# Ternary fc weights by absolute value and sign on the scalar engine, and another split of the first loads over two queues

## The edit

The first half of fc is made ternary another way: the scalar engine takes absolute values (with sums) and signs, and the vector engine compares and multiplies. The second half's sum moves from the scalar to the vector engine. The loads of u, v, fast_b and gate go to the sync queue behind the first half of fc, followed at once by W1 and the biases; the second half of fc and w_proj go to the scalar engine's queue behind x. TensorE gets six extra products of ones ("warm"), whose result is not used. Steps change place in all three tables; in the tables full and last, which are not shown, they are the same steps, most moved by less than two slots.

```diff
 SLOTS = {
     "first": {
-        -38.3: [("stats", "A", 0, 0)],
-        -24.3: [("fetch", "A", 0, 0)],
-        -21.9: [("signs", "A", 0, 0)],
-        -21.3: [("signs", "A", 0, 1)],
-        -19.9: [("norm", "A", 0, 0)],
-        -18.9: [("factors", "A", 0, 0)],
-        -17.6: [("load", "A", 0, 0)],
-        -17.3: [("signs", "A", 0, 2), ("load", "A", 0, 1)],
-        -13.3: [("weights", "A", 0, 0)],
-        -12.3: [("load", "A", 1, 1), ("weights", "A", 0, 1)],
-        -8.6: [("factors", "A", 0, 1)],
-        -8.3: [("turn", "A", 0, 0)],
-        -7.9: [("load", "A", 1, 0), ("factors", "A", 0, 2)],
-        -7.3: [("signs", "A", 0, 3), ("weights", "A", 0, 2), ("split", "A", 0, 0)],
-        -6.3: [("z", "A", 0, 0)],
-        -5.6: [("weights", "A", 0, 3), ("split", "A", 0, 1), ("weights", "A", 0, 4)],
-        -5.3: [("weights", "A", 0, 5)],
-        -4.9: [("masks", "A", 0, 0)],
-        -3.3: [("weights", "A", 0, 6)],
-        -1.9: [("weights", "A", 0, 7)],
...
+        -37.3: [("stats", "A", 0, 0)],
+        -36.3: [("load", "A", 0, 1)],
+        -35.9: [("signs", "A", 0, 0), ("factors", "A", 0, 0)],
+        -34.6: [("factors", "A", 0, 1)],
+        -34.3: [("weights", "A", 0, 0)],
+        -33.3: [("weights", "A", 0, 1), ("norm", "A", 0, 0)],
+        -32.3: [("signs", "A", 0, 1)],
+        -29.3: [("signs", "A", 0, 2)],
+        -27.6: [("turn", "A", 0, 0)],
+        -26.6: [("warm", "A", 0, 6)],
+        -26.3: [("signs", "A", 0, 3)],
+        -22.6: [("factors", "A", 0, 2), ("split", "A", 0, 0)],
+        -16.3: [("weights", "A", 0, 2)],
+        -10.6: [("z", "A", 0, 0)],
+        -10.3: [("load", "A", 0, 0)],
+        -6.3: [("load", "A", 1, 1), ("weights", "A", 0, 3)],
+        -5.9: [("weights", "A", 0, 4)],
+        -3.6: [("masks", "A", 0, 0)],
+        -3.3: [("split", "A", 0, 1), ("weights", "A", 0, 5), ("stats", "A", 0, 1)],
+        0.4: [("fetch", "A", 0, 2), ("weights", "A", 0, 6)],
+        0.7: [("load", "A", 1, 0), ("weights", "A", 0, 7)],
...
@@ sync queue
-                    if s.name == "fetch" and s.number == 0:
-                        fetch(sp, ("fc1",))
-                    elif s.name == "fetch" and s.number == 1:
-                        fetch(sp, ("proj", "W1", "b1", "w2", "bc", "b2"))
-                    elif s.name == "fetch":
+                    if s.name == "fetch":
...
-            fetch(sp, ("fc0",))
+            fetch(sp, ("fc0", "u", "v", "fast_b", "gate", "W1", "b1", "w2", "bc", "b2"))
@@ scalar engine
-            fetch(act, ("u", "v", "fast_b", "gate"))
+            fetch(act, ("fc1", "proj"))
...
-                    if s.name == "signs" and s.number == 1:
-                        act.wait_ge(loaded["fc1"], 16)
-                        for t in range(HT // 2, HT):
-                            last = nc.scalar.activation(spare[:, t - HT // 2, :], fc_in[:, t, :], ACT.Abs,
+                    if s.name == "signs" and s.number == 0:
+                        act.wait_ge(loaded["fc0"], 16)
+                        for t in range(HT // 2):
+                            last = nc.scalar.activation(fc_mag[:, t, :], fc_in[:, t, :], ACT.Abs,
                                                         accum_out=fc_sum[:, t:t + 1])
-                        last.then_inc(sums_done, 1)
+                        last.then_inc(fc_summed, 1)
+                        act.wait_ge(fc_summed, 1)
+                        here = flat(fc_in[:, 0:HT // 2, :])
+                        nc.scalar.activation(here, here, ACT.Sign).then_inc(fc_signed, 1)
@@ vector engine
                         t0, t1 = n * HT // 2, (n + 1) * HT // 2
-                        dve.wait_ge(loaded[f"fc{n}"], 16)
                         if n == 0:
+                            dve.wait_ge(fc_summed, 1)
+                        else:
+                            dve.wait_ge(loaded["fc1"], 16)
                             then(nc.vector.tensor_reduce(fc_sum[:, t0:t1], fc_in[:, t0:t1, :], AX_X, ALU.add,
                                                          apply_absolute_value=True))
-                        else:
-                            dve.wait_ge(sums_done, 1)
...
+                        if n == 0:
+                            dve.wait_ge(fc_signed, 1)
+                            for t in range(t0, t1):
+                                last = nc.vector.scalar_tensor_tensor(fc_in[:, t, :], fc_mag[:, t, :],
+                                                                      fc_half[:, t:t + 1], fc_in[:, t, :],
+                                                                      ALU.is_gt, ALU.mult)
+                        else:
+                            for t in range(t0, t1):
+                                last = nc.vector.tensor_scalar(fc_below[:, t - t0, :], fc_in[:, t, :],
+                                                               fc_low[:, t:t + 1], None, ALU.is_lt)
...
@@ TensorE
+                    if s.name == "warm":
+                        pe.wait_ge(memset_done, 3)
+                        for _ in range(s.number):
+                            nc.tensor.matmul(bank[1][:, 0:P], ones[:, :], ones[:, :], start=True, stop=True)
```

More of the change, by code:

```diff
@@ L48 @@
-        -8.3: [("turn", "A", 0, 0)],
-        -7.9: [("load", "A", 1, 0), ("factors", "A", 0, 2)],
-        -7.3: [("signs", "A", 0, 3), ("weights", "A", 0, 2), ("split", "A", 0, 0)],
-        -6.3: [("z", "A", 0, 0)],
-        -5.6: [("weights", "A", 0, 3), ("split", "A", 0, 1), ("weights", "A", 0, 4)],
-        -5.3: [("weights", "A", 0, 5)],
-        -4.9: [("masks", "A", 0, 0)],
-        -3.3: [("weights", "A", 0, 6)],
-        -1.9: [("weights", "A", 0, 7)],
-        -0.6: [("stats", "A", 0, 1)],
@@ L58 @@
[L58 to L62, removed]
-        4.7: [("stats", "A", 1, 0)],
[L64 to L78, removed]
-        22.7: [("turn", "B", 0, 1)],
-        23.4: [("stats", "A", 2, 0)],
@@ L81 @@
[L81 to L84, removed]
[50 rows of a table added]
         27.1: [("crest", "B", 0, 0)],
         27.4: [("exp", "C", 0, 0), ("mix", "C", 0, 0)],
-        28.7: [("turn", "A", 2, 0), ("mix", "C", 0, 1)],
[2 rows of a table added]
         29.7: [("mix", "C", 0, 2)],
-        30.7: [("mix", "C", 0, 3)],
-        31.4: [("z", "A", 2, 0), ("mix", "C", 0, 4)],
[2 rows of a table added]
         32.1: [("mix", "C", 0, 5)],
@@ L94 @@
         34.1: [("total", "C", 0, 0)],
[L95 to L100, removed]
[7 rows of a table added]
         40.7: [("pool", "C", 0, 2)],
-        43.4: [("base", "C", 0, 3)],
-        44.7: [("pool", "C", 0, 3), ("gate", "C", 0, 2)],
-        47.4: [("gate", "C", 0, 3)],
[4 rows of a table added]
     },
     "full": {
-        -27.3: [("load", "A", 3, 1)],
[1 row of a table added]
@@ L108 @@
         -3.3: [("stats", "B", 1, 0)],
         -1.9: [("norm", "B", 1, 0)],
-        -0.9: [("stats", "A", 2, 1)],
-        0.4: [("turn", "B", 1, 0)],
-        1.1: [("norm", "A", 2, 1)],
[3 rows of a table added]
         2.4: [("hidden", "B", 1, 0, 0)],
[L114 to L118, removed]
-        8.4: [("hidden", "B", 1, 1, 0), ("hidden", "B", 1, 1, 1)],
@@ L120 @@
[L120 to L154, removed]
[16 rows of a table removed]
[9 rows of a table added]
         9.4: [("peak", "B", 1, 0)],
@@ L173 @@
         11.4: [("turn", "D", 0, 0)],
[9 rows of a table removed]
[28 rows of a table added]
+    },
+    "last": {
[24 rows of a table added]
         18.1: [("mix", "C", 1, 4)],
[1 row of a table removed]
[2 rows of a table added]
         20.1: [("mix", "C", 1, 6)],
@@ L310, in all_steps @@
             about = (phase, b, half)
-            if name in ("weights", "signs", "split", "factors", "masks", "fetch"):
+            if name in ("weights", "signs", "split", "factors", "masks", "fetch", "warm"):
                 out.append(Step(name, number=half))
@@ L442, in macaron @@
         Wc_in = X[3][1][:, :, :].rearrange("p (k n) d -> p k (n d)", k=KT)
-        fc_below, spare = (X[3][0], X[3][1]), hid
+        fc_mag, fc_below = X[3][0], X[3][1]
         bank = [ctx.enter_context(nc.psum_tensor(f"bank{n}", [P, 512], F32)) for n in range(8)]
@@ L459, in macaron @@
         sums_done, below_done, signs_done = sem("sums_done"), sem("below_done"), sem("signs_done")
+        fc_summed, fc_signed = sem("fc_summed"), sem("fc_signed")
         proj_signed, split_done, idle_done = sem("proj_signed"), sem("split_done"), sem("idle_done")
@@ L637, in do @@
                     elif s.name == "signs" and s.number == 3:
-                        act.wait_ge(sums_done, 2)
+                        act.wait_ge(sums_done, 1)
                         for t in range(KT):
@@ L733, in do @@
                         nc.vector.tensor_scalar(fc_half[:, t0:t1], fc_scale[:, t0:t1], 0.5, None, ALU.mult)
+                        nc.vector.reciprocal(fc_inv[:, t0:t1], fc_scale[:, t0:t1])
                         then(nc.vector.tensor_scalar(fc_low[:, t0:t1], fc_scale[:, t0:t1], -0.5, None, ALU.mult))
-                        for t in range(t0, t1):
```

(24 more changed lines are left out.)

## What the kernel has to compute

```python
def _bitlinear(x, w_latent):
    scale = clip(mean(abs(w_latent), axis=1), 1e-05, None)
    tern = clip(round(w_latent / scale), -1.0, 1.0)
    return x @ (tern * scale).T

def ffn(x):                       # x is layernormed; w_fc 1024x256, w_proj 256x1024
    h = _bitlinear(x, w_fc) + gate * (x @ v.T @ fast_b.T @ u.T)     # rank 16
    r = maximum(h, 0.0)
    return _bitlinear(r * r, w_proj)

def attn(x):                      # x is layernormed
    s = tanh(x @ W1.T + b1) @ w2.T + b2
    e = exp(s - max(s))
    ctx = cumsum(e * x) / cumsum(e)
    return tanh(concatenate((ctx, x)) @ Wc.T + bc)

x = x + 0.5 * ffn(layernorm(x))
x = x + attn(layernorm(x))
x = x + 0.5 * ffn(layernorm(x))
```

## The kernel as it stood

| what | value |
|---|---|
| time, median of 3 runs (lowest to highest) | 806.86 us (805.33 to 807.11) |
| the profiled execution: its own time; its span | 805.23 us; 803.1 us |
| busy share: TensorE, vector, scalar | 96%, 82%, 70% |
| granted TensorE clock, mean | 0.998 |
| TensorE's longest waits: for fast_b; for ffn, 8 times | 12.9 us; 3.7 us |
| writing V; from us to the end of u_nat, first half | 0.56 us; 1.24 us |
| z's four products at the start | one about every 0.43 us |
| fc transposes at 22.9 us; proj transposes at 25.5 us, 8 each | 1.91 us; 1.20 us |

### Its profile

How to read it: one execution, slowest core, us unless ns; L and a number is a source line. 1 busy time by engine, 2 the same in 40 slices (tenths; PEclk the granted TensorE clock), 3 DMA queues, 4 the chain that set the end, 5 groups by cost and what they waited for, 6 DMA issues and landing times.

```text
span 803.1 us, 13676 instructions
## 1 busy us (share of the span) xinstructions
PE 773.1 (96%) x4700; PEld 675.5 (84%) x4700; DVE 655.0 (82%) x1656; ACT 559.7 (70%) x1024; POOL 76.6 (10%) x105
## 2 busy tenths in 40 slices
PE   2999999999999999999999999999999999999996
PEld 2889988888888888988889888888888888887885
DVE  6778888977799768988599786997889789978844
ACT  3877755756877578775777666876677765847774
POOL 1001110010010101001011010200200010001000
PEclk9999999999999999999999999999999999999999
DMA  8030000000020000200002000100000000000001
GB/s 270 3 113 19 1 1 1 1 1 1 28 80 1 1 1 27 80 1 0 1 27 80 1 1 27 49 5 1 1 27 28 1 1 1 27 7 22 27 26 53
DMA packets 10916, 21.00 MB, mean 26 GB/s; under 512 B 2512, under 2 KB 4192, under 8 KB 10848
## 3 DMA queue, kind: packets, MB, share of 16 engines
q1 hardware_dynamic: 9216, 19.53, 6.9%
q10 hardware_dynamic: 1632, 0.61, 0.4%
HBM read 11.75 MB, written 8.39 MB: 25 GB/s over the span
## 4 chain that ended last, share of the span: by engine, by line
PE 80%; DVE 9%; ACT 4%; issue 3%; DMA 2%; SPq 0%; DVEq 0%; ACTq 0%
PE bank L1036 25%; PE bank L1021 25%; PE bank L1070 11%; PE bank L1025 6%; PE bank L1055 5%; PE bank L998 4%; PE bank L1009 3%; DVE r2l L850 2%; ACT r2h L675 2%; DMA proj_in<-in_L_ffn_w_proj_dram 2%; DVE fc_in L951 1%; ACT sq L677 1%; DVE ffn L858 1%; PE bank L990 1%; DVE bn L818 1%
## 5 line engine op out<-in xcount | busy, mean ns | idle before, releaser
L1036 PE MATMUL bank<-projT,r2h 128*128 128x256 f32 x1024 | 257.5, 285 | 5.4 <-DVE ffn L858 3.7
L850 DVE TENSOR_TENSOR r2l<-sq,r2h 128x512 fp32r<-128x512 f32 x256 | 174.4, 686 | 101.4 <-ACT sq L677 100.7
L668 ACT ACTIVATE r<-bank,fc_scale 128x512 f32<-128x512 f32 x256 | 176.3, 689 | 112.5 <-PE bank L1025 112.1
L1036 PE MATMUL bank<-projT,r2l 128*128 128x256 f32 x1024 | 253.2, 279 | 0.0
L1036 PEld LDWEIGHTS bank<-projT,r2h 128*128 128x128 f32 x1024 | 192.3, 188 | 23.1 <-DVE r2l L850 11.6
L1021 PE MATMUL bank<-xh,fcT 128*128 128x512 f32 x512 | 204.6, 400 | 0.7 <-DVE hid L879 0.5
L1021 PE MATMUL bank<-xl,fcT 128*128 128x512 f32 x512 | 202.0, 395 | 0.0
L1036 PEld LDWEIGHTS bank<-projT,r2l 128*128 128x128 f32 x1024 | 192.3, 188 | 8.3
L677 ACT ACTIVATE sq<-r 128x512 f32<-128x512 f32 x256 | 160.3, 626 | 3.7 <-DVE r2l L850 3.7
L675 ACT ACTIVATE r2h<-r 128x512 fp32r<-128x512 f32 x256 | 160.6, 627 | 0.0
L1021 PEld LDWEIGHTS bank<-xh,fcT 128*128 128x128 f32 x512 | 96.1, 188 | 14.4 <-DVE hid L879 0.7
(11 more groups left out here) (116 smaller groups left out, 947.9 us busy)
## 6 DMA issues: line engine op xcount, KB each, us to landing
out_dram<-X SPq DMA_DIRECT2D x32, 256.0 KB, 2.2
X<-in_L_attn_x_dram SPq DMA_DIRECT2D x15, 512.0 KB, 5.4
fc_in<-in_L_ffn_w_fc_dram SPq DMA_DIRECT2D x2, 512.0 KB, 7.5
proj_in<-in_L_ffn_w_proj_dram SPq DMA_DIRECT2D x1, 1024.0 KB, 12.4
X<-in_L_attn_x_dram ACTq DMA_DIRECT2D x1, 512.0 KB, 5.3
X<-in_L_attn_Wc_dram SPq DMA_DIRECT2D x1, 512.0 KB, 5.5
W_in<-in_L_attn_W_dram SPq DMA_DIRECT2D x1, 256.0 KB, 12.4
b1b<-in_L_attn_b_dram SPq DMA_DIRECT2D x1, 128.0 KB, 12.1
```

The costliest lines, as they stand in the source:

```text
L668: nc.scalar.activation(r[t % 3][:, :], work[s.bank][:, :], ACT.Relu, scale=fc_scale[:, s.j:s.j + 1]).then_inc(relu_done, 1)
L850: nc.vector.tensor_tensor(r2l[t % R2][:, :], sq[t % 2][:, :], r2h[t % R2][:, :].bitcast(F32), ALU.subtract).then_inc(r2l_done, 1)
L1036: last = nc.tensor.matmul(acc[c // 2][:, (c % 2) * D:(c % 2 + 1) * D], half[t % R2][:, c * P:(c + 1) * P], projT[:, s.j, :], start=(s.j == ...
```

## Forecast, written ahead of the run

TensorE, busy 96% of the span, was taken as bound at the start by the chain x, transposes, low half, z: 3.0 us later, about 1.5 back, net 1.5 slower, the rest 0 plus or minus 1; 808.0 us, 804.8 to 810.8.

## Measured

The edit hardly moved the run time (-0.18%).

The kernel after takes 805.25 us (median of 17 runs, 804.64 to 805.56); the kernel before, timed beside it, takes 806.79 us (17 runs, 805.33 to 807.11). The ratio is 0.9982 with a 95% interval of 0.9975 to 0.9989: 1.5 us faster, 0.2%. The forecast was 808.0 us, slower.

What follows compares the result with a forecast made beforehand.

Steps and rivals of the forecast that it cites:

- I expect gate to land about as before: Start of the kernel: gate lands about as before, behind u and fast_b on the other queue; no gain counted.
- net of 1.5 us: Start of the kernel: low half of x 3.0 us later, about 1.5 us back from TensorE's clock, so 1.5 us slower.
- the cost at the start: Ahead of the first up product: the change makes the start 1.5 us slower.
- the other side: Whole kernel: about 804.5 us if gate and fast_b land 2 us earlier and waits shorten; faster by over 0.2%, chance 0.28.
- second condition: Rest of the kernel: retimed tables take 1 to 2 us out of the waits for ffn and the low halves.
- less competition once w_proj is through: Sync queue at the start: it meets less competition after w_proj, given as why gate and fast_b might land 2 us earlier.
- the vector engine's order: Vector engine at the start: V, u, norm, second half of fc, then low half of x, ending at 24.4 us, 3.0 later.
- TensorE's full clock for z and the transposes of fc: TensorE at the start: warming products bring its clock to the full level there, giving back about 1.5 us.
- The retimed tables: Rest of the kernel: reordered tables worth 0, plus or minus 1 us; ffn, the longest cause of waiting, is 3.7 us in all.
- the old chain: Before the change: chain to z ran through w_proj, landed at 16.37 us; vector engine stood at proj_sum; low half ended 21.4.

## Looking back

### Why the prediction was wrong

**The main cause.** The change is faster because of its new loads, and by less than they bring, because its new order of work costs time. Single edits on one chip show it. With the new loads alone, the kernel before took 802.79 us against 806.49: 3.7 us faster. With everything except the products of ones it took 806.24 us, so the rest of the change gives 3.45 us back. The products of ones bring 1.0 us again (805.27 us with them, taken with the old tables for the rest of the kernel). Without them the change was level with the kernel before (ratio 0.9997, 0.9988 to 1.0007).

The traces show what the loads do. fast_b is a kilobyte read in single elements, and the product that makes V waits for it. On the scalar engine's queue, behind x and u, it let that product start at 12.9 or 13.0 us in two traces and at 17.1, 17.2 and 17.5 us in three; on the sync queue, behind the first half of fc and u, at 12.1 to 12.9 us in all six. When it is late in the kernel before, the scalar engine's pass over w_proj stands behind V's input, the vector engine waits 1.51 us for that pass, and the low half of x (its rounding remainder, which the first products wait for) ends at 23.7 us and not at 21.4. In the kernel after, it ends at 23.4 to 23.5 us, so there the early landing is spent almost wholly on the new order. The new loads alone did more than steady the landing: against the trace of before whose landing was early too, their first product of "down" (the first use of w_proj) starts 2.5 us earlier, at 30.07 and not at 32.53 us. The vector engine no longer waits 1.16 us for the pass over w_proj, and eight transposes of fc take 1.12 us and not 1.91. How the 3.7 us divide between fast_b, w_proj and TensorE's pace was not measured one by one.

**The step that failed: "I expect gate to land about as before."** With it the forecast put the new loads of u, v, fast_b and gate at nothing, when with w_proj's they are worth 3.7 us. "Before" was one execution, and an untypical one: it had the early landing and took 805.23 us, below all 17 timed runs, whose median was 806.8. The forecast then took the landing of this fast execution and the time of the typical one, and added a cost to the latter: 808.0 is 1.1 more than 806.9. (The forecast's own net of 1.5 us would give 808.4; no reason stands for the difference.) Another execution of the kernel before, of 806.13 us, has fast_b at 17.12 us. The error of 2.75 us comes to about 1.6 from this baseline, 0.8 from the cost at the start (the first down product came 0.3 us later than in the trace of before, not 1.1) and 0.3 from what lies behind that product. The sign could be doubted from the times alone: the profiled execution was 1.6 us below the median.

The forecast did name the other side, faster if gate and fast_b land 2 us earlier, at 804.5 us, with the chance of 0.28 that it gave to over 0.2% faster. Against the execution of 806.13 us they land 4.5 us earlier (12.62 us). But its second condition, shorter waits for ffn from the retimed tables, did not come, and its reason, less competition once w_proj is through, was not tested. That the time came so near to 804.5 us is in part luck. The median moved by just under 0.2%, for which it had given 0.32.

**Right in mechanism, too large in size: the vector engine's order.** The forecast said that V, u, norm and the second half of fc, now behind fast_b, bring the low half of x to 24.4 us, 3.0 later. It ended at 23.54, 2.1 later, as V's input came at 14.32 and not 14.75, and the small operations and V, u and the passes took 9.2 us and not 9.7. That this order is a cost two runs show. With the old loads put back into the kernel after, which happened to land early (12.96 us), it was 1.15 us slower than the kernel before beside it (805.81 against 804.66 us, ratio 1.0014, 1.0000 to 1.0028); the forecast had said 1.5 for the start. And with the second half of fc and norm put ahead of V, so that they fill the 2.75 us of idle time, and the products of ones taken out, it took 802.75 us, 1.9 less than the kernel before on that chip. Its first down product started at 30.41 us, against 34.05 with the order of the change and no products of ones, and 32.87 in the kernel after.

**Right in mechanism: the products of ones.** The forecast gave TensorE's full clock for z and the transposes of fc 1.5 us. Taking the products of ones out of the kernel after cost 1.0 us (806.24 against 805.27) and brought back a scatter of 1.6 us; z's later products then stood 0.43 us apart and eight transposes took 1.91 us and not 1.03, after TensorE had been idle for 2.83 us. This agrees with the Trainium skill, "TensorE: Matmul & The Clock Gate", Part 1, which has the array start at half its clock until activity lifts it, and calls the moment "run-variable". In the kernel before five such products bought 0.3 us, within the uncertainty (ratio 0.9995, 0.9986 to 1.0005), but their ten executions lay within 0.85 us, against 2.3 us for 25 of the kernel before. With fast_b late, a trace at the close spacing took 806.13 us and one at the wide spacing 807.29, and of ten executions of the kernel before on that chip five took 805.8 to 806.2 us, four 807.0 to 807.3, and one 806.75. So much of that scatter may be TensorE's pace, and not the landing; this is argued from two traces.

**Right: the rest of the kernel.** The retimed tables were taken as 0, plus or minus 1. With the old tables full and last the kernel took 805.27 us, as with the new (805.25). The waits for ffn were 3.7 us before, 4.5 after, and 3.6 with the old tables.

**Not enough alone: w_proj.** The trace of before shows the scalar engine waiting 1.62 us for w_proj at 16.37 us, and the forecast built the old chain on it. That holds for the early landing only; when fast_b is late, the scalar engine does not wait for w_proj at all. Asking for w_proj ahead of three blocks of x, with fast_b left where it was, changed little: 805.86 us, ratio 0.9992 (0.9983 to 1.0001), with fast_b at 17.5 us in its trace. No trace has w_proj early and fast_b early with the other loads as before, so w_proj's own share stays open.

**Open.** Why fast_b lands at 13 or at 17 us with the same program was not settled. In the execution with 17.1 us v and u took 14.1 and 14.2 us from issue, not 8.4 and 8.5, so the whole queue was late and not fast_b alone. The Trainium skill, "DMA: Bandwidth & Descriptors", "Queues, rings and completion order", has each DMA engine take turns between the queues packet by packet. The landings are no test of that: with the old loads the small pieces share the engines with 3.5 MB of large blocks on the other queue, with the new ones with 2 MB, but the old loads landed both early and late. No run here shows the turns themselves. Also unexplained is why on one of the chips the kernel before took 804.1 to 805.2 us in all seven runs; the one trace with the old loads taken there had the early landing. The kernel after was not run on that chip. If it takes there what it took on the other two, 804.9 to 805.3 us, an estimate, it is no faster there than before. Nor was it found why some 0.4 us of the gain lie behind the first down product, which is so with the old tables too.

### What to carry to other kernels

Hold the profiled execution's own time against the timed runs before reading a wait out of its trace: if it lies at their edge, the wait that sets the median may not be in it, and a second trace is worth more than a finer sum. A scatter of 1 to 2 us in a kernel whose body runs alike was here a sign of a late load or of TensorE's pace at the start. Where one small load releases a chain, put work that does not need it ahead of it in the waiting engine's order, as the run of 802.75 us did. And try the small loads on the other queue: here that, with w_proj asked for earlier, was worth 3.7 us.

### What was not expected of the hardware

The landing of fast_b has two values some 4 us apart and nothing between them in eleven traces: 12.1 to 13.0 us and 17.1 to 17.5 us. TensorE's pace at the start is as variable: in two traces with the same work and the same idle time of 0.8 us ahead of u's transposes (one of the kernel before, one of it with w_proj asked for earlier) the same eight transposes of fc took 1.03 us in one and 1.91 us in the other, while the granted-clock column stood at 1.00 in both.
